# Gate and up weights laid out transposed in memory, so that TensorE turns none, and the last rows of both share a chunk

### What does this kernel compute?

```python
def _L0_ffn_ref(x, gate_Wq, up_Wq, down_Wq, gate_scale, gate_zero, up_scale, up_zero, down_scale, down_zero):
    GROUP = 64
    def dequantize(W_q, scale, zero):
        out, half = W_q.shape
        hi = W_q >> 4 & 15
        lo = W_q & 15
        w = jnp.stack([hi, lo], axis=-1).reshape(out, half * 2).astype(scale.dtype)
        w = w.reshape(out, -1, GROUP)
        w = (w - zero[:, :, None]) * scale[:, :, None]
        return w.reshape(out, half * 2)
    ...
    g = jnp.einsum('bsh,ih->bsi', x, Wg)
    u = jnp.einsum('bsh,ih->bsi', x, Wu)
    h = jax.nn.silu(g) * u
    return jnp.einsum('bsi,hi->bsh', h, Wd)
x = x + _layernorm(_L0_attn_ref(_layernorm(x, axis=-1), L0_attn_Wq, ...), axis=-1)
x = x + _layernorm(_L0_ffn_ref(_layernorm(x, axis=-1), L0_ffn_gate_Wq, ...), axis=-1)
```

### Which lines change?

The host hands over all the packed weights and tables transposed, and gate's and up's rows with the even ones of each 256 ahead of the odd ones. A word's high and low half are unpacked into two planes instead of neighbours, and the planes, scaled, are cut straight from SBUF. The tables of all chunks are gone from SBUF: each matrix of a chunk has its zeros and scales loaded along with its words, with a table's row copied to 32 partitions, in nine DMAs instead of one. The down weights are prepared two chunks of rows by 512 columns at a time. The last chunk holds 64 rows of gate and 64 of up side by side in one product. The rows of the norm ahead of the stage are written even columns first. The loops are written out instead of run by a register.

```diff
--- before.py
+++ after.py
@@ -65,7 +65,7 @@
...
-    def on_vector(self, dve, r, wait_source, source, target, done):
+    def on_vector(self, dve, r, wait_source, source, target, done, arranged=lambda ap: ap):
...
         for s in range(2):
-            nc.vector.tensor_scalar(target(s), source(s), self.mv[:, s, 0:1], self.rstd[:, s:s + 1],
+            nc.vector.tensor_scalar(target(s), arranged(source(s)), self.mv[:, s, 0:1], self.rstd[:, s:s + 1],
                                     ALU.subtract, ALU.mult).then_inc(done, 1)
...
-                x_norm.on_vector(dve, i, lambda s: dve.wait_ge(x1_done, 2 * i + s + 1),
-                                 lambda s: X1[:, s, :], lambda s: XN[:, s, :], norm_done)
+                x_norm.on_vector(dve, i, lambda s: dve.wait_ge(x1_done, 2 * i + s + 1), lambda s: X1[:, s, :],
+                                 lambda s: XN[:, s, :].rearrange("p (two j q) -> p j q two", two=2, q=P), norm_done,
+                                 lambda ap: ap.rearrange("p (j q two) -> p j q two", two=2, q=P))
...
+    tasks, beside = [(GATE, 0, 0), (UP, 0, 0)], {}
+
+    def put(c, b, task):
+        beside[c, b] = len(tasks)
+        tasks.append(task)
+    for c in range(FULL - 1):
+        put(c, 0, (DOWN, c // 2, c % 2))
+        put(c, 1, (GATE, c + 1, 0))
+        if c + 1 < FULL:
+            put(c, 2, (UP, c + 1, 0))
+    PAIRS = FULL // 2
+    put(FULL - 1, 0, (DOWN, PAIRS, 0))
+    put(FULL - 1, 1, (GATE, FULL, 0))
+    put(FULL - 1, 2, (DOWN, PAIRS, 1))
+    put(FULL, 0, (DOWN, PAIRS + 1, 0))
+    put(FULL, 1, (DOWN, PAIRS + 1, 1))
+    ready = {c: max(m for m, t in enumerate(tasks) if t[0] != DOWN and t[1] == c) + 1 for c in range(CHUNKS)}
...
+    def loads(task):
+
+        kind, at, half = task
+        cols = slice(half * BANK, (half + 1) * BANK)
+        if kind == DOWN and at < PAIRS:
+            return [(0, P, at * P, None, DOWN, cols)]
+        if kind == DOWN and at == PAIRS:
+            return [(0, 3 * RUN, at * P, None, DOWN, cols), (3 * RUN, RUN, at * P, None, DOWN, cols)]
+        if kind == DOWN:
...
+        if at == FULL:
+            return [(0, P, 0, slice(of * REST, (of + 1) * REST), of, slice(FULL * P, inter)) for of in (GATE, UP)]
+        return [(0, P, 0, slice(0, P), kind, slice(at * P, (at + 1) * P))]
+
+    copies = [sum(1 + 2 * (n // RUN) for _, n, _, _, _, _ in loads(t)) for t in tasks]
+
+    def loaded_by(m):
+        return 16 * sum(copies[i] for i in range(m % 2, m + 1, 2))
...
+            def load(m):
+                slot = m % 2
+                if m >= 2:
+                    sp.wait_ge(scaled, m - 1)
+                for first, n, row, into, kind, cols in loads(tasks[m]):
+                    words, scales, zeros = quantised[kind]
                     if kind == DOWN:
...
+                        sp.dma_start(RAW[first:first + n, slot, :], words[row:row + n, cols]
+                                     ).then_inc(raw_loaded[slot], 16)
                     else:
...
+                        sp.dma_start(RAW[:, slot, :].rearrange("p (j i) -> p j i", j=JC)[:, :, into],
+                                     words.rearrange("(j p) i -> p j i", p=P)[:, :, cols]
+                                     ).then_inc(raw_loaded[slot], 16)
+                    for r in range(n // RUN):
+                        part = slice(first + r * RUN, first + (r + 1) * RUN)
+                        for table, dst in ((zeros, ZEROS), (scales, SCALES)):
+                            if kind == DOWN:
+                                g = row // RUN + r
+                                sp.dma_start(dst[part, slot, :], table[g:g + 1, cols].broadcast_to([RUN, BANK])
+                                             ).then_inc(raw_loaded[slot], 16)
+                            else:
+                                of_run = table.rearrange("(j r) i -> r j i", j=JC)[r:r + 1, :, cols]
+                                width = cols.stop - cols.start
+                                sp.dma_start(dst[part, slot, :].rearrange("p (j i) -> p j i", j=JC)[:, :, into],
+                                             of_run.broadcast_to([RUN, JC, width])).then_inc(raw_loaded[slot], 16)
+
+            for m in range(3):
+                load(m)
+            for c in range(CHUNKS):
+                n = height(c)
+                for b in range(NB):
+                    if (c, b) in beside and beside[c, b] + 1 < len(tasks):
+                        load(beside[c, b] + 1)
+                    for buf, done, dram, stored in ((HH, hi_done, h_hi, hi_stored), (HL, lo_done, h_lo, lo_stored)):
+                        sp.wait_ge(done, NB * c + b + 1)
+                        sp.dma_start(dram[c * P:c * P + n, b * BANK:(b + 1) * BANK], buf[0:n, b % 2, :]
+                                     ).then_inc(stored[b % 2], 16)
...
         @block.tensor
         def _(pe):
-            def prepare(chunk, kind):
-                m, slot = weights(chunk, kind)
-                n = height(chunk)
-                wait_positive(pe, cut_lo, m - 1)
-                pe.wait_ge(scaled, m + 1)
-                for k in range(KC):
-                    if kind == DOWN:
-                        last = nc.tensor.transpose(WT[0:n, slot, k * P:(k + 1) * P], W[:, slot, k * n:(k + 1) * n],
-                                                   ident[:])
-                    else:
-                        last = nc.tensor.transpose(WT[:, slot, k * P:k * P + n], W[0:n, slot, k * P:(k + 1) * P],
-                                                   ident[0:n, 0:n])
-                last.then_inc(turned, 1)
-
-            def multiply(chunk, coming):
-                c, n, parity = number(chunk), height(chunk), chunk[1]
+            for c in range(CHUNKS):
+                pe.wait_ge(cut_lo, ready[c])
                 for b in range(NB):
-                    if b == 0:
-                        pe.wait_ge(cut_lo, 6 * chunk[0] + 3 * parity + 2)
-                    pe.wait_ge(h_done, NB * c + b - 1 + FREE)
+                    i = NB * c + b
+                    if i >= 2:
+                        pe.wait_ge(h_done, i - 1)
                     tok = slice(b * BANK, (b + 1) * BANK)
-                    for kind, out, done in ((GATE, GP, gate_product), (UP, UP_, up_product)):
-                        o = out[0:n, b % 2, :]
+                    for kind, out, done in ((GATE, GP, gate_product), (UP, UP_, up_product))[:1 if c == FULL else 2]:
+                        o = out[:, b % 2, :]
                         for k in range(KC):
-                            wh, wl = (w[:, kind, parity, k, 0:n] for w in (w_hi, w_lo))
+                            wh, wl = (w[:, kind, c % 2, k // JC, (k % JC) * P:(k % JC + 1) * P] for w in (w_hi, w_lo))
                             nc.tensor.matmul(o, wh, x2_hi[:, k, tok], start=(k == 0), stop=False)
                             nc.tensor.matmul(o, wh, x2_lo[:, k, tok], start=False, stop=False)
                             last = nc.tensor.matmul(o, wl, x2_hi[:, k, tok], start=False, stop=(k == KC - 1))
                         last.then_inc(done, 1)
-                    for of, kind in aside(chunk, coming, b):
-                        prepare(of, kind)
-            all_chunks(pe, prepare, multiply, lambda kind: None)
...
         @block.vector
         def _(dve):
-            dve.sem_inc(h_done, FREE)
-
-            def unpack(chunk, kind):
-                m, slot = weights(chunk, kind)
-                rows, packed = extent(kind, chunk)
-                wait_positive(dve, shifted, m)
-                dve.wait_ge(raw_loaded[slot], 16 * (3 * chunk[0] + (3 * chunk[1] + kind) // 2 + 1))
-                raw = RAW[0:rows, slot, 0:packed]
-                pair = NIBBLES[0:rows, 0:2 * packed].rearrange("p (j two) -> p two j", two=2)
-                nc.vector.tensor_scalar(pair[:, 0, :], raw, 4, 15, ALU.logical_shift_right, ALU.bitwise_and)
-                nc.vector.tensor_scalar(pair[:, 1, :], raw, 15, None, ALU.bitwise_and).then_inc(unpacked, 1)
-                wait_positive(dve, turned, m - 1)
+            def unpack(m):
+                task, slot = tasks[m], m % 2
+                n, planes = shape(task)
+                if m:
+                    dve.wait_ge(shifted, m)
+                dve.wait_ge(raw_loaded[slot], loaded_by(m))
+                for part, plane, odd in unpacks(task):
+                    if odd:
+                        last = nc.vector.tensor_scalar(NIBBLES[part, plane, :], RAW[part, slot, :], 15, None,
+                                                       ALU.bitwise_and)
+                    else:
+                        last = nc.vector.tensor_scalar(NIBBLES[part, plane, :], RAW[part, slot, :], 4, 15,
+                                                       ALU.logical_shift_right, ALU.bitwise_and)
+                last.then_inc(unpacked, 1)
+                if m >= 2:
+                    dve.wait_ge(cut_lo, m - 1)
                 dve.wait_ge(unpacked, m + 1)
```

(240 more changed lines are left out.)

11 lines of the change are left out of this document (removed).

### What does the profiler show before the change?

How to read it: one execution, slowest core, us unless ns; L and a number is a source line. 1 busy time by engine, 2 the same in 40 slices (tenths; PEclk the granted TensorE clock), 3 DMA queues, 4 the chain that set the end, 5 groups by cost and what they waited for, 6 DMA issues and landing times. The chain is left out here.

```text
span 2937.0 us, 44251 instructions
## 1 busy us (share of the span) xinstructions
PE 2807.6 (96%) x18096; PEld 1229.6 (42%) x18096; DVE 1280.2 (44%) x1625; ACT 897.3 (31%) x1599; POOL 969.8 (33%) x553
## 2 busy tenths in 40 slices
PE   6999899999999999989789999999999998999998
PEld 3446333333333333234344444444444443444443
DVE  5333877877878778246532322322322320010001
ACT  3211466666666666710111111111111110000000
POOL 0000376677676777722222222222222220001001
PEclk9999999999999999999889999999999999999999
DMA  4222001101101100032221111111111113223220
GB/s 165 76 79 81 28 27 31 28 16 31 40 16 29 34 11 2 1 129 93 79 47 43 44 38 43 44 38 43 44 38 43 44 30 113 68 67 116 86 67 29
DMA packets 156915, 152.65 MB, mean 52 GB/s; under 512 B 46448, under 2 KB 135024, under 8 KB 156784
## 3 DMA queue, kind: packets, MB, share of 16 engines
q1 hardware_dynamic: 156784, 150.78, 16.4%
HBM read 100.80 MB, written 49.81 MB: 51 GB/s over the span
## 5 line engine op out<-in xcount | busy, mean ns | idle before, releaser
L730 POOL TENSOR_TENSOR c_prob<-c_prob 128x1024 f32<-128x1024 f32 (+1 forms) x288 | 604.9, 2121 | 512.5 <-ACT c_prob L626 510.0
L642 DVE TENSOR_REDUCE c_maxes<-c_s 128x2 f32<-128x1024 f32 (+3 forms) x640 | 645.7, 1059 | 190.0 <-PE c_s L482 189.5
L626 ACT ACTIVATE c_prob<-c_s 128x512 f32<-128x512 f32 (+1 forms) x1152 | 598.1, 571 | 323.9 <-PE c_s L504 185.0
L504 PE MATMUL c_s<-c_q,c_k 97*128 97x512 f16 (+3 forms) x1280 | 368.8, 354 | 8.5 <-ACT c_prob L626 0.6
L1135 DVE SCALAR_TENSOR_TENSOR e_h<-e_up,e_silu 128x512 f32<-128x512 f32 (+1 forms) x88 | 60.8, 691 | 579.6 <-PE e_up L1097 579.6
L1184 POOL TENSOR_TENSOR e_hl<-e_h,e_hh 128x512 f16<-128x512 f32 (+1 forms) x88 | 101.9, 1158 | 588.6 <-ACT e_hh L1158 588.6
L519 PE MATMUL c_ctx<-c_prob,v_sb 128*32 128x512 f32 (+3 forms) x2560 | 295.1, 542 | 0.2 <-ACT c_c L615 0.2
L1095 PE MATMUL e_gp<-x_hi,e_w_hi 128*128 128x512 f16 (+1 forms) x704 | 267.9, 381 | 2.5 <-DVE e_w_lo L1125 2.5
L1096 PE MATMUL e_gp<-x_lo,e_w_hi 128*128 128x512 f16 (+1 forms) x704 | 267.7, 380 | 0.0
L1097 PE MATMUL e_gp<-x_hi,e_w_lo 128*128 128x512 f16 (+1 forms) x704 | 267.6, 380 | 0.0
L1095 PE MATMUL e_up<-x_hi,e_w_hi 128*128 128x512 f16 (+1 forms) x704 | 266.8, 379 | 0.0
(11 more groups left out here) (141 smaller groups left out, 3288.2 us busy)
## 6 DMA issues: line engine op xcount, KB each, us to landing
h_hi<-e_hh SPq DMA_DIRECT2D x84, 128.0 KB, 1.8
h_lo<-e_hl SPq DMA_DIRECT2D x84, 128.0 KB, 1.8
f_h_hi<-h_hi SPq DMA_DIRECT2D x7, 1344.0 KB, 8.5
f_h_lo<-h_lo SPq DMA_DIRECT2D x7, 1344.0 KB, 6.9
b_x<-L_attn_x SPq DMA_DIRECT2D x16, 512.0 KB, 6.3
c_q<-qk_hi SPq DMA_DIRECT2D x64, 128.0 KB, 3.0
d_x<-L_attn_x SPq DMA_DIRECT2D x16, 512.0 KB, 5.2
x_dram<-d_x SPq DMA_DIRECT2D x16, 512.0 KB, 2.6
```

The source lines that it names most:

```text
L504: last = nc.tensor.matmul(S2[:, h % 2, at:at + w], K[:, g % 2, k * P:(k + 1) * P], Q[:, g % 2, b, h, q:q + w], start=True, stop=not diag)
L626: nc.scalar.activation(prob(g, s, 0, w)[:, h, :], S2[:, h % 2, 0:w], ACT.Exp, scale=exp_scale).then_inc(exp_done, 1)
L642: last = nc.vector.tensor_reduce(MAXES[:, g % 2, t // TPB, heads, t % TPB, u], S1[:, heads, at:at + w], AX.X, ALU.max)
L730: return nc.gpsimd.tensor_tensor(one, one, two, ALU.add)
```

### How long did it take before?

| | us |
|---|---|
| median of 3 runs (lowest to highest) | 2937.51 (2935.68 to 2938.97) |
| the profiled execution's own time | 2938.82 |
| its span in the profile | 2937.0 |
| TensorE (PE) busy | 2807.6 |
| VectorE (DVE) busy | 1280.2 |
| GpSimd (POOL) busy | 969.8 |
| ScalarE (ACT) busy | 897.3 |

### What did the forecast say?

TensorE was taken to bound gate and up; 56 us of transposes and 21 us of last-chunk matmuls, together 76 us, would go and 2 us be added: 2937.5 - 76 + 2 = 2863 us, range 2855 to 2872.

### Faster or slower?

The kernel now needs 2.7% less time.

| | before | after |
|---|---|---|
| median, us (lowest to highest) | 2938.24 (2935.68 to 2940.21) | 2857.7 (2857.25 to 2858.13) |
| span of the profiled execution, us | 2937.0 | 2855.7 |
| TensorE (PE) busy, us | 2807.6 | 2725.0 |
| GpSimd (POOL) busy, us | 969.8 | 1016.2 |
| TensorE instructions | 18096 | 17472 |

Each median is of four runs. The ratio is 0.9727, 95% interval 0.9715 to 0.9739: 80.5 us less, where 74 were forecast. Beside the experiments further down the kernel before took 2942.97 us (2938.11 to 2943.10); executions of one kernel fell some 4 us apart there, so that stages are compared by their profiles.

What follows compares the result with a forecast made beforehand.

Steps and rivals of the forecast that it cites:

- the lead-in: Before gate and up's first matmul: table loads and two turns go, 18 DMAs must land; even, give or take 4 us.
- The bound: In gate and up, TensorE is busy 970.04 of 970.10 us, so work taken from it shortens time one for one.
- The turns: In gate and up, 64 groups of eight transposes at 0.87 us each leave the stage, 56 us.
- The last chunk: At the end of gate and up, 96 matmuls instead of 192, at 0.216 us each: 21 us less.
- The loads: On SyncE's queue, 27 loads a chunk at 0.59 us take 16 us, beside 41 us of matmuls.
- The strongest way to a slower kernel: Gate and up's repeated-row loads take 2.00 us each, 54 us a chunk; queue-bound, about 3150 us; slower by over 0.2%: 0.04.
- The small terms: At the ends: SiLU after the last chunk's shared product, about 1 us more; reordered norm rows before the stage, maybe 1 us.

### Why was the prediction right, and its lead-in too long?

Here the lead-in is the stretch from the end of the stage before to the first matmul of gate and up, and the hand-over the one from the last matmul of gate and up to the first of the projection down.

The main cause: TensorE was busy for 970.04 of the 970.10 us of gate and up, and the change took 77 us of work from it. 56 us were the transposes, 21 us the second product of the last chunk. Nothing that it added took their place.

- **The bound.** The prediction took TensorE as the one bound of the stage. After the change it is busy for 893.00 us of a window of 893.00, which ends 0.2 us before the stage's last matmul does.
- **The turns.** The prediction priced a group of eight transposes at the distance between the matmul ahead and the one behind, 0.87 us, and not at the 1.04 us that the row shows as their duration; 64 of them are 56 us. With the turning left out of the kernel before and all else as it was, the stage fell from 970.1 to 914.7 us, by 55.4 us. With transposes that nobody needs put back into the kernel after, it rose from 893.2 to 949.3 us, by 56.1 us. Loops written out and other loads are no part of it: the kernel before without the transposes, and the kernel after with the last chunk's product made twice, make the same 4224 matmuls, with the old loops and loads and with the new, in 914.7 and 914.2 us.
- **The last chunk.** It priced 96 matmuls at 0.216 us, 21 us. A matmul with 64 output rows starts the next one no sooner than one with 128: the starts of those in the kernel before's last chunk, shown below, are 0.21 to 0.22 us apart. With the shared product made twice in the kernel after the stage was 914.2 us, 21.0 us longer.
- **The loads.** 27 loads a chunk were put at 16 us of SyncE's queue, beside 41 us of matmuls. They took 13 us, and TensorE never waited for one in the stage. The strongest way to a slower kernel, 2.00 us for each load and a stage bound by the queue at about 3150 us in all (3157 by its own terms), did not come: a load with a repeated row took 0.43 us. The 2.00 us had been mostly a wait for the loads ahead of it: with the four small table loads of the kernel before issued late, the loads that then followed the large tables took 1.4 to 2.3 us instead.
- **The step that was mis-sized: the lead-in.** It was taken as even, give or take 4 us: tables' loads and two turns go, 18 loads come. It fell from 22.0 to 18.45 us, 3.6 us. Up's words and tables were there 10.7 instead of 13.4 us behind the end of the stage before, 2.7 us sooner. Issuing four table loads later was worth 2.2 us in the kernel before; what in the change gave the 2.7 us was not separated. The turn of up's matrix, 2.06 us from the multiplication's end to the cut, went too, but 1.35 us of it came back: the multiplication ahead took 3.25 us instead of 1.90.
- **The small terms.** SiLU, which in the last chunk now comes behind the shared product, cost 0.65 us of hand-over (1 expected). The norm ahead of the stage, whose rows are now written in another order, took 1230 ns instead of 810 for 128 rows on VectorE, and TensorE waited 12.7 instead of 12.3 us for them: 0.4 us (1 expected). The projection down, which nothing changed, was 1.4 us shorter: at its start, behind some 12 us of idling in both kernels, TensorE ran at a granted clock of 0.50 (1.2 GHz) for three pairs of matmuls 0.85 us apart instead of six, before they came 0.43 us apart at 1.00 (2.4 GHz). That was not foreseen, and it doesn't follow from the change alone, so it counts as luck: with the transposes put back into the kernel after it was six pairs again, and the projection down took 471.4 us instead of 470.2.

The pieces by the two profiles: 0.2 us less up to the end of the stage before, 3.6 less in the lead-in, 76.8 less in the stage (from its first matmul to the end of its last), 0.6 more in the hand-over, 1.4 less behind it; together 81.4 us, and the spans differ by 81.3. The prediction had 74. What it missed is the lead-in, the clock at the start of the last stage and 1 us of the 2 that it allowed for SiLU and the norm. The rows of the lead-in, before: the end of the stage before, the start on up's words, the first matmul.

```profile
1460.10 1.22 DVE L856 TENSOR_TENSOR x_lo<-d_xt,x_hi 128x1024 f16<-128x1024 f32 x1 [0.48 <-ACT x_hi L887]
...
1474.71 0.43 DVE L1114 TENSOR_SCALAR e_nibbles<-e_raw 128x512 int32<-128x512 int32 x1 [3.19 <-DMA e_raw<-L_ffn_up_Wq]
...
1483.33 0.60 PE L1095 MATMUL e_gp<-x_hi,e_w_hi 128*128 128x512 f16 x1 [2.53 <-DVE e_w_lo L1125]
```

The same after:

```profile
1459.91 1.22 DVE L856 TENSOR_TENSOR x_lo<-d_xt,x_hi 128x1024 f16<-128x1024 f32 x1 [0.48 <-ACT x_hi L888]
...
1471.83 0.43 DVE L1091 TENSOR_SCALAR e_nibbles<-e_raw 128x512 int32<-128x512 int32 x1 [2.46 <-DMA e_scales<-L_ffn_up_scale]
...
1479.58 0.61 PE L1073 MATMUL e_gp<-x_hi,e_w_hi 128*128 128x512 f16 x1 [20.77 <-DVE e_w_lo L1105]
```

Matmuls with 64 output rows in the last chunk of the kernel before:

```profile
2452.56 0.38 PE L1095 MATMUL e_up<-x_hi,e_w_hi 128*64 128x512 f16 x1
2452.78 0.38 PE L1096 MATMUL e_up<-x_lo,e_w_hi 128*64 128x512 f16 x1
2452.99 0.38 PE L1097 MATMUL e_up<-x_hi,e_w_lo 128*64 128x512 f16 x1
```

How the lead-in's multiplication on GpSimd came to 3.25 us is seen in three timelines, at the same place in each: VectorE cuts gate's low part while GpSimd scales up. The kernel before, where VectorE reads its matrix from PSUM:

```profile
1476.78 1.22 DVE L1125 SCALAR_TENSOR_TENSOR e_w_lo<-e_wt,e_w_hi 128x1024 f16<-128x1024 f32 x1
...
1476.88 1.90 POOL L1174 TENSOR_TENSOR e_w<-e_w,e_up_s 128x1024 f32<-128x1024 f32 x1 [3.28 <-DMA e_down_s<-L_ffn_down_scale]
```

The same kernel with the turning left out, where both of VectorE's inputs lie in SBUF:

```profile
1476.66 1.22 DVE L1116 SCALAR_TENSOR_TENSOR e_w_lo<-e_w,e_w_hi 128x1024 f16<-128x1024 f32 x1
...
1476.90 2.74 POOL L1165 TENSOR_TENSOR e_w<-e_w,e_up_s 128x1024 f32<-128x1024 f32 x1 [3.61 <-DMA e_down_s<-L_ffn_down_scale]
```

The kernel after; its two POOL lines are the scaling of gate, with VectorE idle, and of up:

```profile
1469.51 2.34 POOL L1168 TENSOR_TENSOR e_w<-e_w,e_scales 128x1024 f32<-128x1024 f32 x1 [6.26 <-DVE e_w L1097]
...
1473.77 1.22 DVE L1105 SCALAR_TENSOR_TENSOR e_w_lo<-e_w,e_w_hi 128x1024 f16<-128x1024 f32 x1
1473.93 3.25 POOL L1168 TENSOR_TENSOR e_w<-e_w,e_scales 128x1024 f32<-128x1024 f32 x1 [2.08 <-DVE e_w L1097]
```

With PSUM as VectorE's source the two overlap and GpSimd takes its 1.90 us. With SBUF it takes 0.84 us more (2.74 against 1.90) in the one and 0.91 us more (3.25 against 2.34) in the other, nearly the 0.98 and 1.06 us for which VectorE's instruction runs on after GpSimd's has begun. The Trainium skill, "SBUF — State Buffer", section "Who interferes with whom", says that a VectorE instruction with two SBUF inputs contends with a GpSimd instruction that reads SBUF; these three rows agree.

### What carries over to other kernels?

Where one engine is busy for a whole stage, price each piece of its work by the distance between the starts of its neighbours, and check how many such pieces lie inside the stage and how many at its seams: here the pieces came to 76.4 us, and the stage became 76.8 us shorter. Moving an operand of VectorE from PSUM to SBUF can also slow GpSimd down, here by 0.84 and 0.91 us a multiplication; look which GpSimd work overlaps it before counting the step that goes as won. To read a cost off a load in a queue, look at what stands ahead of it.

### What did the runs show of the hardware?

- Scaling 128x1024 f32 values on GpSimd took 1.90 us with one scale for 64 neighbours and 2.34 us with a scale of its own for each of 512 columns, VectorE idle in both. Which property of the operand makes the difference was not tried.
- A group of eight f32 transposes of 128x128, with matmuls around them, took 0.87 us of TensorE at full granted clock, 0.11 us each; the row itself shows 1.04 us. In the lead-in of the kernel before, at a granted clock of 0.50, the row of eight shows 1.97 us.
- VectorE wrote 128x1024 f32 values in 810 ns in order and in 1230 ns with even and odd columns sorted apart.
